# Remainder blocks 6 to 11 of the first two row tiles: transposed by DMA instead of on TensorE

**Trace summary.** The page is one execution under the profiler, slowest core; times in us unless marked ns, Lnnn a source line. Parts: engine busy times, 40 slices in busy tenths (PEclk is TensorE's granted clock), DMA queues, the critical chain, the costliest instruction groups (busy, mean ns, idle before and its releaser), DMA issues.

```text
span 216.3 us, 3718 instructions
## 1 busy us (share of the span) xinstructions
PE 210.8 (97%) x1402; PEld 118.2 (55%) x1402; DVE 164.4 (76%) x290; ACT 51.5 (24%) x68; POOL 80.5 (37%) x108
## 2 busy tenths in 40 slices
PE   7999999999999999999999999999999999999993
PEld 6855555545555555555555555555568655546692
DVE  2897987089931999549999999999449149599984
ACT  4698889131002000002020020120020361100001
POOL 4557597010005000004683664745701502615350
PEclk9999999999999999999999999999999999999998
DMA  6999993999909900160000000100100100000010
GB/s 226 380 407 308 229 197 75 152 181 195 210 21 209 204 0 0 26 167 6 18 18 20 18 20 12 26 18 18 27 6 3 33 10 0 20 13 18 16 35 6
DMA packets 34410, 19.20 MB, mean 89 GB/s; under 512 B 31268, under 2 KB 31496, under 8 KB 34396
## 3 DMA queue, kind: packets, MB, share of 16 engines
q1 hardware_dynamic: 31198, 16.74, 32.4%
q0 software_dynamic: 1408, 1.44, 2.8%
q10 hardware_dynamic: 1790, 0.83, 1.5%
HBM read 11.83 MB, written 0.71 MB: 58 GB/s over the span
## 4 chain that ended last, share of the span: by engine, by line
PE 97%; ACT 1%; DVE 1%; issue 0%; POOL 0%; POOLq 0%; DVEq 0%
PE acc L780 85%; PE acc L864 4%; PE acc L751 2%; PE acc L858 2%; PE tp L768 1%; PE acc L935 1%; PE acc L873 1%; PE acc L942 1%; PE acc L954 1%; ACT RT L374 0%; PE acc L946 0%; PE acc L793 0%; PE acc L871 0%; DVE row_b L663 0%; ACT std L435 0%
## 5 line engine op out<-in xcount | busy, mean ns | idle before, releaser
L780 PE MATMUL acc<-RH,RT 128*128 128x512 f16 (+3 forms) x651 | 143.4, 348 | 0.2 <-ACT RT L374 0.2
L780 PEld LDWEIGHTS acc<-RH,RT 128*128 (+1 forms) x651 | 62.8, 98 | 58.4 <-issue 0.7
L780 PE MATMUL acc<-RL,RT 128*128 128x512 f16 (+4 forms) x341 | 85.5, 347 | 0.0
L342 POOL DMA_INDIRECT row_b<-y_scratch,idx x44 | 50.4, 1145 | 82.0 <-DVE idx L634 68.8
L780 PEld LDWEIGHTS acc<-RL,RT 128*128 (+3 forms) x341 | 33.0, 97 | 30.4
L416 ACT ACTIVATE prod<-acc,t1s 128x1354 f32<-128x1354 f32 x8 | 11.1, 1386 | 54.0 <-PE acc L780 33.9
L611 DVE SCALAR_TENSOR_TENSOR prod<-A,c,prod 128x1354 f32<-128x1354 f32 (+1 forms) x9 | 14.5, 1610 | 11.9 <-ACT prod L425 6.0
L571 DVE SCALAR_TENSOR_TENSOR row_a<-A,row_b 128x1354 bf16<-128x1354 f32 (+1 forms) x11 | 16.5, 1565 | 8.0 <-DMA row_b<-col_scratch 8.0
L627 DVE TENSOR_TENSOR prod<-prod,row_a 128x1354 f32<-128x1354 f32 (+5 forms) x14 | 17.7, 1268 | 5.6 <-DMA row_a<-col_scratch 5.1
L571 DVE SCALAR_TENSOR_TENSOR row_b<-A,row_a 128x1354 bf16<-128x1354 f32 (+1 forms) x11 | 16.5, 1569 | 6.4 <-DMA row_a<-col_scratch 6.4
L508 DVE SCALAR_TENSOR_TENSOR RL<-A,rdS,RH 128x1354 f16<-128x1354 f32 (+1 forms) x11 | 18.2, 1658 | 3.8 <-ACT RH L359 3.3
(11 more groups left out here) (124 smaller groups left out, 154.6 us busy)
## 6 DMA issues: line engine op xcount, KB each, us to landing
A<-adj_dram SPq DMA_DIRECT2D x8, 677.0 KB, 11.7
row_a<-col_scratch SPq DMA_DIRECT2D x2, 677.0 KB, 5.2
row_b<-y_scratch,idx POOLq DMA_INDIRECT x44, 2.4
row_b<-col_scratch SPq DMA_DIRECT2D x1, 677.0 KB, 5.6
A<-adj_dram SPq DMA_DIRECT2D x2, 320.0 KB, 4.5
prod<-xt_dram SPq DMA_DIRECT2D x1, 384.0 KB, 4.2
A<-adj_dram ACTq DMA_DIRECT2D x1, 357.0 KB, 3.6
A<-adj_dram SPq DMA_DIRECT2D x1, 357.0 KB, 6.2
```

What stands on the lines that cost most here:

```text
L342: pool.indirect_dma_start(z[0:P, q % 2, k, :], None, y_dram[:, :], bass.IndirectOffsetOnAxis(ap=idx[0:P, q % 2, k:k + 1], axis=0)).then_in ...
L780: last = nc.tensor.matmul(acc[0:m, place, to:to + z_ - a], RT[0:rows_k, block_k, bass.ds(i * P, m)], moving[0:rows_k, k, a:z_], start=k == ...
```

**Old kernel.**

| | before |
|---|---|
| median of 3 runs | 218.55 us (218.45 to 218.62) |
| profiled execution, its own time | 218.24 us |
| span of its profile | 216.3 us |
| TensorE (PE) busy | 210.8 us, 97% of the span |
| VectorE busy | 164.4 us, 76% |
| GpSimd busy | 80.5 us, 37% |
| ScalarE busy | 51.5 us, 24% |
| chain that ended last | PE 97%, ScalarE 1%, VectorE 1% |
| L780 (all products of full tiles) in that chain | 85% of the span |
| L768 (transposes on PE) in that chain | 1% |
| granted TensorE clock | 0.997 of full speed |

**Task.**

```python
def _laplacian(A):
    d = jnp.sum(A, axis=-1)
    dinv = 1.0 / jnp.sqrt(d)
    return A * dinv[:, None] * dinv[None, :]

def _poly(A, theta):              # theta has two entries
    t = jax.nn.sigmoid(theta)
    P = jnp.eye(N); seg = P
    for i in range(theta.shape[0]):
        seg = seg @ A
        P = P + seg * t[i]
    return P

S = _laplacian(_poly(_laplacian(A), theta))
rank = jnp.argsort(jnp.argsort(-S, axis=-1), axis=-1)
S = S * jnp.where(rank < 4, 1.0, 0.0)     # the four largest of each row
y = (S @ x) @ W.T + b
out = _layernorm(x + y)
```

**Change tried.** Blocks 16 to 21 of row tiles 0 and 1 are no longer in `FILLS`. Each row tile's six blocks are written to RT by one DMA transpose, issued on SyncE's queue after all the loads and ahead of the transposes of row tile 2. TensorE waits for both ahead of block 6, the first that reads them. The wait ahead of block 10 for the copies of the last two fills goes, with the twelve transposes on TensorE and the two copies on VectorE.

```diff
-    FILLS = [(0, 0, 8), (0, 8, 16), (1, 0, 8), (1, 8, 16), (0, 16, BH + BL), (1, 16, BH + BL)]
+    SENT = BH + 6
+    FILLS = [(0, 0, 8), (0, 8, SENT), (1, 0, 8), (1, 8, SENT)]
...
+        sent_landed = [sem(f"sent_landed{t}") for t in range(NT)]
...
+            def send_blocks(i):
+
+                sp.wait_ge(lo_ready, at[i])
+                sp.wait_ge(mixed_ready, at[i])
+                sp.dma_start_transpose(RT[:, SENT:BH + BL, i * P:(i + 1) * P],
+                                       RL[:, i, (SENT - BH) * P:NL]).then_inc(sent_landed[i], 16)
+
...
+            send_blocks(0)
+            send_blocks(1)
             transpose_by_dma(2)
             transpose_by_dma(3)
...
                 lo_part(t)
-                if n == 4:
-                    fill(4)
-                    fill(5)
                 if n == T - 2:
...
                 pe.wait_ge(lo_ready, at[k])
+                if k == SENT - BH:
+                    pe.wait_ge(sent_landed[0], 16)
+                    pe.wait_ge(sent_landed[1], 16)
                 if k == T - 1:
-                    pe.wait_ge(tp_copied, len(FILLS) - 2)
                     pe.wait_ge(dup_landed, 48)
                 last0 = products(0, 0, P, k)
                 last1 = products(1, 1, P, k)
-                if k == 2:
-                    pe.wait_ge(mixed_ready, at[1])
-                    transpose_blocks(4)
-                    transpose_blocks(5)
```

**Outcome.** The kernel needs nearly the same time, 0.33% less.

The kernel takes 217.68 us after the change (217.65 to 217.81, 7 runs) against 218.50 us before (218.20 to 218.62, 7 runs): a ratio of 0.9967 with a 95% interval from 0.9958 to 0.9976, which is 0.5 to 0.9 us less.

What follows compares the result with a forecast made beforehand. The prediction took TensorE, busy for 97% of the span, to bound the kernel. Taking the twelve transposes' 0.67 us from 218.55 us gave 217.9 us, between 217.5 and 218.7 us.

Steps and rivals of the forecast that it cites:

- TensorE's time alone: Behind block 2 of the first two row tiles, twelve transposes leave TensorE's stream, moving the end forward by 0.67 us.
- TensorE's price of a transpose: Twelve transposes behind block 2, from 20.70 us to the next product at 21.37 us, hold TensorE for 0.67 us.
- VectorE's copies bring nothing by themselves: VectorE loses two copies out of PSUM; no gain by itself, since TensorE ran on without a gap there.
- The new transposes land in time: Ahead of block 6, needed near 31.0 us: the two DMA transposes land by 28 us, 3 us early.
- The shift of the queue behind them: Everything behind the new pair moves back some 2.1 us; the last tile's duplicated rows still arrive 1 us early.
- The way to the other side: Pair lands up to 7 us after issue near 27.8 us, stalling block 6 by 3.9 us: 221.8 us; slower has chance 0.15.

**Why the prediction was right, and where it was off.**

**The main cause.** The prediction took the gain to be TensorE's time alone, and that held. The kernel is faster because twelve transposes of 128 x 128 no longer hold TensorE, which is busy 97% of the time. They took 0.67 us between the last product of one block and the first of the next. With these twelve transposes alone put back into the changed kernel it took 218.22 us, a ratio of 0.9998 to the kernel before (interval 0.9989 to 1.0007): the gain was gone.

**The sum.** Forecast was 218.55 - 0.67 = 217.9 us, in a range of 217.5 to 218.7 us; measured were 217.68 us, 0.82 us less than before, with an interval of 0.5 to 0.9 us that holds the 0.67. Within the profiles the products move up by 0.69 us, once a lag of 0.2 us from ahead of these transposes, behind a later load, is taken out, and the spans' medians went from 216.5 us before (27 later executions) to 215.9 us after. The runs do not resolve the rest of 0.15 us: the kernel before itself had a median of 218.50 us beside the changed kernel and of 218.34 us in the later executions.

**TensorE's price of a transpose.** The price of the twelve transposes was read from the step between starts, 20.70 to 21.37 us, and not from the busy time of 0.83 us or from 219 ns for one: 0.67 / 12 = 56 ns. The Trainium skill, page "TensorE: Matmul & The Clock Gate", section "Wait — 56ns, not 53.3ns?", gives a gap of 55 to 56 ns from one matmul of 128 columns to the next at 2.4 GHz; the trace agrees, at a granted clock of 1.00 in that stretch and with a weight load for each transpose.

**VectorE's copies bring nothing by themselves.** This held. With two equal copies put back, 1.01 us of VectorE's time, and the transposes still away the kernel took 217.79 us (218.34 us before) and its span 215.8 us (216.5 us before). TensorE already ran without a gap there, so sooner remainders were of no use to it.

**The new transposes land in time.** The prediction had the two DMA transposes landed by 28 us, 3 us ahead of block 6, as they were smaller and issued earlier than row tile 2's, which had taken at most 9.8 us to land. They landed at 26.6 and 27.2 us, and block 6 began at 31.2 us, without a wait. The date held, but the early issue brought little of it: the first took 16.5 us, and landed 0.3 us behind a load issued just ahead of it. With the transposes left out altogether the span was 215.8 us, against 215.9 us with them; the times of that kernel, 217.49 to 218.76 us, scatter too widely to say as much. The Trainium skill, page "DMA: Bandwidth & Descriptors", section "Rules for kernel authors", advises to issue a DMA early, compute, and wait late on its semaphore; the trace agrees: issued at 10.06 us, landed 16.5 us later, waited for at 31.2 us, no idle time.

**The shift of the queue behind them was smaller than forecast.** The prediction moved everything behind the pair by 2.1 us, the step between the landings of two whole transposes of row tile 2. Against the kernel before, the last of the copies that fill the last row tile's missing rows moved by 1.33 us (31.50 to 32.83 us). Against the changed kernel with the pair left out, where that copy went out at 30.86 us, it moved by 1.97 us; with VectorE's copies put back it went out at 33.10 us, 1.60 us behind the kernel before. The loads' last landing differs too, 26.2 us in the kernel before, 26.3 us in the changed kernel and 25.0 us without the pair, so from single traces the pair's own share is known only as 1.3 to 2.0 us. The error was on the safe side. When these copies land no trace shows, but TensorE came to them near 38.1 us and did not wait.

**The way to the other side was there, but smaller.** The prediction priced a late pair at a stall of 3.9 us and 221.8 us, by a landing up to 7 us after an issue near 27.8 us. With the pair issued behind row tile 3's transposes, the second of it at 30.20 us, TensorE stalled for 1.76 us and the kernel took 219.81 us by the median of four executions, a ratio of 1.0108 (interval 1.0058 to 1.0157); one of the four took 222.38 us, for a reason that stays open. What was too large is the landing time: 7.2 us was the longest landing of any transpose of RL in the kernel before, and in the profiled execution the pair behind tile 3's took 2.78 us, on a queue from which the loads were gone. So what made the change a gain is not the move alone but its place in the queue as well: the same move a few places later in it loses 1.5 us against the kernel before (219.81 against 218.34 us, by medians).

**What to carry to other kernels.**

Where one engine's stream is the chain from start to end, price what leaves it by the step between the neighbours' starts, and then check whether the new producer lands ahead of the first reader. Here a transpose issued behind loads that were still arriving landed only when they had (16.5 us after its issue), and the work behind it was pushed back by 1.3 to 2.0 us, so each later user needs its own date. The same size took 2.78 us once the loads were gone: read a time to landing from rows issued under the same load.

**What was not expected.**

- The same six-block transposes took 16.5 and 6.4 us to land when issued at 10.06 and 20.8 us, behind the loads, and 2.78 us at 30.20 us. SyncE itself was held for 10.7 us by the first, against 1.2 us each once the loads had landed:

```profile
L247 SPq DMA_TRANSPOSE RT<-RL x2: 1241/1248/1256, 28.9 to 30.2; - x2
...
DMA to landing us min/median/max: 2.8/2.8/2.8
```

This is line L247 of the kernel that issues them behind row tile 3's. Before the change SyncE issued nothing between its last load and 17.21 us, so most of the hold fell into idle time; behind it row tile 2's first transpose went out at 22.66 us instead of 17.21 us, and TensorE waited for none of this. What the hold would cost a kernel with other DMAs due on the same engine at that time no run shows.

- The executions with the VectorE copies put back and those with neither transposes nor copies of these blocks spread over up to 1.3 us, most of it outside the profile's span, while their spans agreed within 0.3 us but for two. Why is open; no run was made for it.
